# A fused transformer layer: the order of the last units, the place of the final sums, the spread of the scatters and the size of the stack loads

## The chip, the cores and the metric

The kernel runs on one core of a Trainium2 chip. Its engines are PE (TensorE, matmuls), DVE (VectorE), ACT (ScalarE), POOL (GpSimd) and SP (SyncE, which only issues transfers). Each follows its own list of instructions and waits for the others by semaphores. The metric is the device time of one execution in microseconds (us), the median of the runs; lower is better.

## What is computed

Eight sequences of 512 tokens with 128 features pass one attention layer with 16 heads of 8 features and page-wise causal masking, then a layer of one shared and eight routed experts with the best two of eight per token; each is followed by a sum with its input and a layer norm.

```python
q = (x @ wq).reshape(B, T, H, D)
lat = x @ w_down
k, v = (lat @ wk_up), (lat @ wv_up)                      # rope on q and k
scores = jnp.where(allowed, einsum('bqhd,bkhd->bhqk', q, k) * scale, min)
x = _layernorm(x + einsum('bhqk,bkhd->bqhd', softmax(scores), v).reshape(B, T, E) @ wo)
normed = x * rsqrt(mean(x * x) + 1e-08) * norm_weight
shared = maximum(normed @ sw1 + sb1, 0) @ sw2 + sb2
scores, idx = top_k(sigmoid(normed @ router_w.T), 2)     # weights: scores / their sum
routed = sum over the two experts e of weight * (maximum(normed @ ew1[e] + eb1[e], 0) @ ew2[e] + eb2[e])
x = _layernorm(x + shared + routed)
```

## The kernel before

Every engine's list is written by a program that walks through numbered steps, from `FIRST` (-52) to `LAST`. A step is only an order: no barrier stands between steps, and an engine runs ahead until one of its waits holds it. Tables of step numbers say when each piece of work is issued; `due(table, step, offset)` gives what falls on a step.

**Attention** takes 40 steps for a batch (`PER_B`), ten slots for each of four groups of heads. In a slot PE makes the scores twice. The first time (L617) DVE takes their maxima (L1024, L1026, L1029); these go through ACT (`mT`, L829) and SP (store L511, read back L515) to DRAM and back into the stacks, and 34 steps later (`LAG`) the scores are made again (L599) and ACT takes their exponentials (L817). For both, q and k of a batch must stand in SBUF as stacks of 63 rows in each half, in bf16 parts that together carry more digits. `PROJECT[b, s]` (s = 0 for q, 1 for k) is the step at which PE projects batch b (L708); DVE (L1060, L1064), POOL (L1330 to L1344) and ACT (L850) turn and split the result into three parts; SP stores them to `scr_qk` eleven steps later (L521; those of (0, 1) go from ACT, L853) and from `LOADS` on reads them back in pieces (`stack_piece`, L529, and L857 on ACT): 12 pieces of 8 rows of 8 KB for each (b, s). The constant rows of the stacks are laid by `place_rows` (L457 to L459) and `zero_rows` (L466), the transposed input by `load_xT` (L450), late constants by L541.

After a batch's last exponentials its finishing steps follow (`OFFSETS` and `BASE`, gathered in `FINISH`): heads, output projection, norm, router, choice of two experts, rank, row numbers. Then POOL writes its normed tokens into the rows of their experts by eight indirect transfers (`SCATTER`, L1398).

**Units.** From the step `END` (354) on, one unit of expert work is issued per step, each over 256 tokens: `shared` units, 16 in all, and `routed` units, 39 in all. PE makes the hidden values (L648 to L650), ACT adds the bias and takes the positive part (L804), PE multiplies by the second weights (L659). A shared unit ends with one DVE add into `x_tok` (L1248). For a routed unit SP loads the rows (`load_tile`, four units ahead), DVE copies weights and splits (L1239, L1259, L1271), works out row numbers (L1278 to L1292), scales the result (L1253, L1264), and POOL writes it to `ys_dram` by two indirect transfers (L1390). The first 17 routed units (`N_FULL`) are full tiles known without the last two batches; after these are scattered, DVE plans the other 22 (`plan_other_tiles`, L964 to L996, at step END + 14) and SP lays the pads. The order in which the units stand is a list: four shared units, then routed 0 to 16 with a shared one after every third, then routed 17 to 38, then the last seven shared.

**Final sums.** When all routed units have been written, SP loads for each batch the pair of its rows (L578), POOL adds the two (L1415), DVE adds them to `x_tok` (L1299) and takes the statistics (L1305 to L1311), POOL makes the reciprocal deviation (L1423, L1425), ACT applies it (L914), and SP stores the output (L583). Batch i's sum stands at step `SUMS + i`, its statistics at the step behind, POOL's and ACT's part at the second step behind. `BIAS` places eight adds of a bias on POOL.

## Time and profile before

| | |
|---|---|
| runs | 641.38, 636.59, 640.85 us; median 640.85 us |
| profiled execution | 626.03 us, of which the span of the core's instructions is 624.7 us |
| granted TensorE clock, mean | 0.914 of full speed |
| PE busy | 511.6 us (82%), 4180 instructions |
| DVE busy | 460.2 us (74%), 1294 instructions |
| ACT busy | 337.0 us (54%), 718 instructions |
| POOL busy | 294.8 us (47%), 315 instructions |
| DMA | 55.23 MB in 50929 packets, mean 88 GB/s |

Busy times of the engines overlap, so they don't add to the span. They are averages over stages: how a stage is bound is read from windows and from the timeline of that stage. A row of the timeline names an instruction's start, its duration and, in brackets, how long its engine stood idle just before it and what ended that; "issue" is a wait for nothing that the profile shows. Times of the trace count from the start of the span.

### The profile page before, as it was taken

To read this page: it belongs to the slowest core of one execution; us is meant where nothing else is said; L and a number is where in the kernel's file an instruction comes from. 1 tells how busy PE (TensorE), PEld (TensorE's weight loads), DVE (VectorE), ACT (ScalarE), POOL (GpSimd) and SP (SyncE) were. 2 spreads that over 40 slices of the span, in tenths; PEclk is the share of its full clock that TensorE was granted. 3 is DMA by queue.
4 is the path that set the end of the run, shared out by engine and by line. 5 is a ranking of instruction groups with operands and counts; after the bars stand their busy time and mean duration, and the time that the engine had idled before them with its cause. 6 is when DMAs were issued, how large, how long until landed. Compare 5 with 4: busy or idle time off the path is not lost.

```text
span 624.7 us, 12512 instructions
## 1 busy us (share of the span) xinstructions
PE 511.6 (82%) x4180; PEld 318.7 (51%) x4180; DVE 460.2 (74%) x1294; ACT 337.0 (54%) x718; POOL 294.8 (47%) x315
## 2 busy tenths in 40 slices
PE   5049699999898898898887877899839999999950
PEld 2013233434333334233342433899829999999950
DVE  4048789999889879899898844478805678878176
ACT  1000387777565656666766764655405555555445
POOL 6210222354482652844707265043464456766476
PEclk9565699999899989999999989799968999999985
DMA  5746323232413322323521501211322122221383
GB/s 122 155 98 145 101 78 94 80 89 62 124 54 90 99 82 71 89 63 102 148 84 32 161 30 48 69 41 50 108 73 57 56 73 77 70 70 59 101 232 101
DMA packets 50929, 55.23 MB, mean 88 GB/s; under 512 B 7874, under 2 KB 44498, under 8 KB 49330
## 3 DMA queue, kind: packets, MB, share of 16 engines
q1 hardware_dynamic: 45586, 43.69, 26.2%
q0 software_dynamic: 4544, 9.45, 4.6%
q10 hardware_dynamic: 736, 1.31, 0.9%
q8 instruction: 33, 0.54, 0.4%
q14 instruction: 30, 0.25, 0.1%
HBM read 34.98 MB, written 19.44 MB: 87 GB/s over the span
## 4 chain that ended last, share of the span: by engine, by line
PE 31%; DVE 30%; issue 12%; POOL 10%; DMA 7%; ACT 3%; SPq 3%; DVEq 2%; another core or an unknown queue 1%; ACTq 1%; POOLq 0%
PE psum L659 8%; POOL xs_dram L1398 5%; DVE mx L1026 4%; PE psum L635 4%; DMA scr_qk<-parts 4%; PE psum L708 3%; DVE mx L1024 3%; PE psum L599 3%; DVE mx L1029 2%; PE psum L650 2%; PE psum L649 2%; PE psum L648 2%; PE psum L617 2%; DVE w_cur L1271 1%; DVE y_out L1253 1%
## 5 line engine op out<-in xcount | busy, mean ns | idle before, releaser
L817 ACT ACTIVATE probs<-psum 128x512 f32<-128x512 f32 x320 | 175.7, 600 | 87.6 <-PE psum L599 84.5
L804 ACT ACTIVATE g_f<-psum,b1T 128x256 f32<-128x256 f32 x220 | 87.3, 477 | 62.6 <-PE psum L650 39.6
L1390 POOL DMA_INDIRECT ys_dram<-y_out,y_row x78 | 78.0, 1000 | 76.5 <-DVE y_out L1264 63.1
L617 PE MATMUL psum<-recycled 63*128 63x384 bf16 (+3 forms) x320 | 77.4, 325 | 35.8 <-DMA recycled<-scr_qk 21.7
L1398 POOL DMA_INDIRECT xs_dram<-xn,row_of x64 | 64.1, 1001 | 80.8 <-DVE xn L1213 64.8
L1024 DVE TENSOR_REDUCE mx<-psum 128x1 f32<-128x512 f32 x128 | 82.6, 681 | 22.8 <-PE psum L617 22.7
L635 PE MATMUL psum<-probs,v_aug 128*32 128x512 f32 (+3 forms) x1024 | 96.6, 452 | 0.0
L1026 DVE TENSOR_REDUCE mx<-psum 128x4 f32<-128x512 f32 x128 | 83.4, 679 | 11.2 <-PE psum L617 10.4
L599 PE MATMUL psum<-recycled 63*128 63x384 bf16 (+2 forms) x320 | 77.7, 309 | 6.4 <-DMA recycled<-scr_m 5.2
L659 PE MATMUL psum<-w_cur,g_f 128*128 128x128 f32 x624 | 77.4, 278 | 3.5 <-issue 2.8
L659 PEld LDWEIGHTS psum<-w_cur,g_f 128*128 128x128 f32 x624 | 74.2, 195 | 4.5 <-issue 3.6
L1330 POOL TENSOR_TENSOR turned<-turned,raw 128x512 f32<-128x512 f32 x15 | 19.1, 1272 | 86.7 <-DVE turned L1064 86.7
L617 PEld LDWEIGHTS psum<-recycled 63*128 63x128 bf16 x320 | 20.9, 96 | 68.2 <-issue 27.5
L1239 DVE CAST w_cur<-w_split 128x1024 fp32r x39 | 28.3, 725 | 36.5 <-remote 14.2
L599 PEld LDWEIGHTS psum<-recycled 63*128 63x128 bf16 x320 | 24.2, 95 | 50.0 <-ACT probs L817 20.4
L1029 DVE TENSOR_REDUCE mx<-psum 128x2 f32<-128x512 f32 x64 | 43.1, 687 | 8.8 <-issue 3.7
L648 PE MATMUL psum<-x_hi,w_cur 128*128 128x256 f32 x156 | 47.5, 305 | 1.7 <-issue 1.4
L617 PE MATMUL psum<-stack 63*128 63x384 bf16 (+2 forms) x192 | 43.5, 303 | 6.0 <-DVE mx L1024 1.8
L649 PE MATMUL psum<-x_lo,w_cur 128*128 128x256 f32 x156 | 44.2, 283 | 4.2 <-issue 4.2
L650 PE MATMUL psum<-x_hi,w_cur 128*128 128x256 f32 x156 | 44.2, 284 | 2.6 <-issue 2.6
L599 PE MATMUL psum<-stack 63*128 63x384 bf16 (+3 forms) x192 | 42.5, 309 | 2.2 <-DMA stack<-scr_m 1.4
L659 PE MATMUL psum<-recycled,g_f 128*128 128x128 f32 x256 | 32.8, 284 | 5.6 <-DVE attn L1089 5.6
(184 smaller groups left out, 954.7 us busy)
## 6 DMA issues: line engine op xcount, KB each, us to landing
recycled<-scr_qk SPq DMA_DIRECT2D x108, 64.0 KB
scr_qk<-parts SPq DMA_DIRECT2D x15, 384.0 KB, 4.2
x_in<-xs_dram SPq DMA_DIRECT2D x39, 132.0 KB
stack<-scr_qk SPq DMA_DIRECT2D x72, 64.0 KB
recycled<-in_L_ffn_ew SPq DMA_DIRECT2D x16, 256.0 KB, 4.7
recycled<-ys_dram SPq DMA_DIRECT2D x16, 256.0 KB, 4.9
xT<-in_L_attn_xT SPq DMA_DIRECT2D x8, 256.0 KB, 10.5
x_tok<-in_L_attn_x SPq DMA_DIRECT2D x8, 256.0 KB, 2.8
```

What stands on the lines that cost most here:

```text
L599: ins = mm(bank_of(*key)[:, at:at + T - kt * P], k_stack[b % NSTACK][rows, j, kt * P:(kt + 1) * P], q_stack[b % NSTACK][rows, j, kt * P:T] ...
L617: ins = mm(bank_of(*key)[:, at:at + width], q_stack[b % NSTACK][rows, j, qt * P:(qt + 1) * P], k_stack[b % NSTACK][rows, j, 0:width], star ...
L635: ins = mm(psum[VW * i:VW * (i + 1), PV_BANK, kt * P:T], v_aug[b % 2][:, 2 * kt + a, window:window + VW], probs[:, probs_at(G, s), c:c + w ...
L648: mm(dst, w[:, 0, at], xh, start=True, stop=False)
L649: mm(dst, w[:, 0, at], xl, start=False, stop=False)
L659: ins = mm(bank[:, j * P:(j + 1) * P], g_f[n % 2][:, t4, j * P:(j + 1) * P], w2[:, t4, :], start=(t4 == 0), stop=(t4 == HT - 1))
L804: ins = activate(g_f[n % 2][:, t4, :], psum[:, (2 * n + k) % 4, c * FT:(c + 1) * FT], ACT.Relu, bias=bias(t4))
L817: activate(probs[:, probs_at(X, sx), :], bank_of("exp", n), ACT.Exp, scale=SCALE).then_inc(s_a_done, 1)
L1024: ins = v.tensor_reduce(mx[b % 2][:, h, 6:7], bank, AXIS_X, ALU.max)
L1026: ins = v.tensor_reduce(mx[b % 2][:, h, 0:4], bank.rearrange("p (a k) -> p a k", k=P), AXIS_X, ALU.max)
L1390: g.indirect_dma_start(ys_dram, bass.IndirectOffsetOnAxis(y_row[u % NBUF][:, j:j + 1], 0), y_out[u % NBUF][:, j, :], None).then_inc(s_ys[u ...
L1398: g.indirect_dma_start(xs_dram, bass.IndirectOffsetOnAxis(row_of[:, k, b * QT + j:b * QT + j + 1], 0), xn[b % 2][:, j, :], None).then_inc( ...
```

## The change

Five parts of the schedule move; the matmuls and the values are the same.

1. **Stack loads.** The features of a head are ordered otherwise in `columns`, k's parts are stored in reverse order (`slot`), and so rows that stood apart in `scr_qk` stand together. Each (b, s) is loaded by six pieces of 24, 24, 16, 16, 8 and 8 rows in place of twelve of 8. The rows of stacks 1 and 2 and one load of xT are issued later.
2. **Projection of (1, 1)** stands at step -6 in place of 1.
3. **Order of the units.** Four shared units, routed 0 to 16 in a row, two shared ones, routed 17 to 38, then ten shared ones in place of seven.
4. **Final sums.** Batch b's sum, its statistics and POOL's part stand in one step, `FINAL[b]`, ACT's in the next. The first follows the last routed unit by five steps in place of six, and batch 7's stands two behind its second shared unit. POOL adds a pair one batch ahead.
5. **Scatters.** Batch 6's eight go from one step (END - 1) to one per step, END to END + 7; batch 7's eight from four steps to five (END + 14 to END + 18).

```diff
-TERMS = [(0, 0), (0, 1), (0, 2), (1, 0), (1, 1), (2, 0)]
+RUNS = [(0, 0, 3), (0, 1, 2), (0, 2, 1)]
...
+    PIECES = 2 * len(RUNS)
...
+    PROJECT[1, 1] = PROJECT[1, 0] + 6
...
     OFFSETS[B - 2] = (7, 8, 11, 13, 14, 14, 15, 16, 21, 21, 24, 25, 26, 28, 29, 29, 30, 30, 31,
-                      31, 32, 32, 33, 33, 34, 35, 39)
+                      31, 32, 32, 33, 33, 34, 35, 40)
...
-    SCATTER = {(b, n): FINISH["scatter", b] + (2 * n if b < B - 3 else n if b == B - 3 else 0 if b == B - 2 else n // 2)
+    SCATTER = {(b, n): FINISH["scatter", b] + (2 * n if b < B - 3 else 2 * n // 3 if b == B - 1 else n)
                for b in range(B) for n in range(TOPK * QT)}
...
     for u in range(N_FULL):
-        units += [("routed", u)] + ([("shared", 4 + u // 3)] if u % 3 == 2 else [])
+        units += [("routed", u)] + ([("shared", 4), ("shared", 5)] if u == N_FULL - 1 else [])
...
-    SUMS = END + place_of["routed", N_TILES - 1] + 6
+    SUMS = END + place_of["routed", N_TILES - 1] + 5
+    FINAL = {}
+    for b in range(B):
+        n = place_of["shared", 2 * b + 1]
+        FINAL[b] = max(SUMS + b, END + n + 2 if n >= N_EARLY else 0)
...
         def stack_piece(b, s, n):
 
             n, hp = divmod(n, 2)
-            i, r = b % NSTACK, HALF * hp + ROW_TERM + D * n
-            src = scr_qk[b, s].rearrange("c (h d j) t -> h c d (j t)", h=2, d=D)[hp]
-            return (q_stack, k_stack)[s][i][r:r + D, :, :].rearrange("d j t -> d (j t)"), src[TERMS[n][s]]
+            first = RUNS[n][s]
+            i, r = b % NSTACK, HALF * hp + ROW_TERM + D * sum(run[2] for run in RUNS[:n])
+            src = scr_qk[b, s].rearrange("(r h j) t -> h r (j t)", h=2, j=NP)[hp]
+            return ((q_stack, k_stack)[s][i][r:r + D * RUNS[n][2], :, :].rearrange("d j t -> d (j t)"),
+                    src[D * first:D * (first + RUNS[n][2])])
...
-                if step == LOADS[0, 0] + 2 * len(TERMS):
+                if step == LOADS[1, 0] + PIECES:
                     place_rows(1)
                     load_xT(2)
-                if step == 2:
+                if step == LOADS[1, 1] + PIECES:
                     place_rows(2)
...
-                i = step - SUMS
-                if 0 <= i < B:
-                    dve.wait_ge(s_ysum, i + 1)
-                    dve.wait_ge(s_y, place_of["shared", 2 * i + 1] + 1)
-                    v.tensor_tensor(x_tok[:, tiles_of(i), :], x_tok[:, tiles_of(i), :], y_pair[:, i, 0, :, :],
+                for b in due(FINAL, step):
+                    dve.wait_ge(s_ysum, b + 1)
+                    dve.wait_ge(s_y, place_of["shared", 2 * b + 1] + 1)
+                    v.tensor_tensor(x_tok[:, tiles_of(b), :], x_tok[:, tiles_of(b), :], y_pair[:, b, 0, :, :],
                                     ALU.add).then_inc(s_comb, 1)
-                if 0 <= i - 1 < B:
-                    b = i - 1
                     dve.wait_ge(s_comb, 9 * b + 1)
...
-                i = step - SUMS
-                if 0 <= i < B:
+                for b in due(FINAL, step):
                     pool.wait_ge(s_bias, B)
-                    pool.wait_ge(s_ysum, i)
-                    pool.wait_ge(s_frstd, 2 * (i - 2))
-                    pool.wait_ge(s_yin[i], 16 * TOPK)
-                    g.tensor_tensor(y_pair[:, i, 0, :, :], y_pair[:, i, 0, :, :], y_pair[:, i, 1, :, :], ALU.add
-                                    ).then_inc(s_ysum, 1)
-                if 0 <= i - 2 < B:
-                    b = i - 2
-                    of_b = slice(b * QT, (b + 1) * QT)
+                    for i in ((0, 1) if b == 0 else (b + 1,)):
+                        if i < B:
+                            pool.wait_ge(s_yin[i], 16 * TOPK)
+                            g.tensor_tensor(y_pair[:, i, 0, :, :], y_pair[:, i, 0, :, :], y_pair[:, i, 1, :, :],
+                                            ALU.add).then_inc(s_ysum, 1)
+                    of_b = tiles_of(b)
                     pool.wait_ge(s_fvar, b + 1)
-                    pool.wait_ge(s_ysum, min(i + 1, B))
-                    pool.wait_ge(s_frstd, 2 * b)
...
-    return (pair * 2 * (E // N_HEAD) + half * (E // N_HEAD) + d).transpose(1, 2, 0).ravel()
+    return (pair * 2 * (E // N_HEAD) + half * (E // N_HEAD) + d).transpose(2, 1, 0).ravel()
```

The rows below are instructions in the order of their engine's list, with line, output, input and shape; x12 means twelve alike in a row. At the start of the program SP's list before, from the store of (0, 0)'s parts to the first pieces of (1, 0):

```order
L521 DMA scr_qk<-parts 128x3x512
L529 DMA recycled<-scr_qk 8x4096 x12
L457 DMA stack<-const 3x8x512
L458 DMA stack<-const 12x8x512
L459 DMA stack<-const 12x8x512
L457 DMA stack<-const 3x8x512
L458 DMA stack<-const 12x8x512
L459 DMA stack<-const 12x8x512
L450 DMA xT<-in_L_attn_xT 128x512
L521 DMA scr_qk<-parts 128x3x512
L466 DMA stack<-const 3x8x512 x2
L529 DMA stack<-scr_qk 8x4096 x2
```

and the same place of the changed list:

```order
L534 DMA scr_qk<-parts 128x3x512
L542 DMA recycled<-scr_qk 24x4096 x2
L542 DMA recycled<-scr_qk 16x4096 x2
L542 DMA recycled<-scr_qk 8x4096 x2
L534 DMA scr_qk<-parts 128x3x512
L479 DMA stack<-const 3x8x512 x2
L542 DMA stack<-scr_qk 24x4096 x2
L542 DMA stack<-scr_qk 16x4096 x2
L554 DMA wo_sb<-in_L_attn_wo 128x128
L534 DMA scr_qk<-parts 128x3x512
```

The seven loads between the first pieces and the store of (1, 0) have moved behind the pieces of (1, 0), and the store of (1, 1) stands right behind the latter. In the middle, POOL's list before, from the scatters of batch 6 (the last eight of the first row) over the norm of batch 7 to those of batch 7 (L1398) between the writes of the routed units (L1390):

```order
L1398 DMA xs_dram<-xn,row_of 35072x132 x14
L1354 TENSOR_SCALAR rstd<-moments 128x4
...
L1371 TENSOR_TENSOR rms<-rms,minus_half 128x4
L1390 DMA ys_dram<-y_out,y_row 9216x128 x14
L1398 DMA xs_dram<-xn,row_of 35072x132 x2
L1390 DMA ys_dram<-y_out,y_row 9216x128 x2
L1398 DMA xs_dram<-xn,row_of 35072x132 x2
L1390 DMA ys_dram<-y_out,y_row 9216x128 x2
L1398 DMA xs_dram<-xn,row_of 35072x132 x4
L1390 DMA ys_dram<-y_out,y_row 9216x128 x18
```

and the scatters of batch 7 in the changed list, up to the end of the routed units without a bias add between:

```order
L1398 DMA ys_dram<-y_out,y_row 9216x128 x14
L1406 DMA xs_dram<-xn,row_of 35072x132 x2
L1398 DMA ys_dram<-y_out,y_row 9216x128 x2
L1406 DMA xs_dram<-xn,row_of 35072x132
L1398 DMA ys_dram<-y_out,y_row 9216x128 x2
L1406 DMA xs_dram<-xn,row_of 35072x132 x2
L1398 DMA ys_dram<-y_out,y_row 9216x128 x2
L1406 DMA xs_dram<-xn,row_of 35072x132
L1398 DMA ys_dram<-y_out,y_row 9216x128 x2
L1406 DMA xs_dram<-xn,row_of 35072x132 x2
L1398 DMA ys_dram<-y_out,y_row 9216x128 x10
```

The eight scatters stand in five rows in place of three, with two writes of a routed unit between each. Ahead of these rows the first row of the list has lost three scatters of batch 6 (x11 in place of x14); they stand between the writes of the first routed units, behind the norm. At the end DVE's list before closes with the sums of the last batches, of which only the first here follows an add of a shared unit:

```order
L1248 TENSOR_TENSOR x_tok<-psum,x_tok 128x256
L1299 TENSOR_TENSOR x_tok<-x_tok,recycled 128x512
L1305 BN_STATS f_stats<-x_tok 128x6 x4
L1308 BN_AGGR f_moments<-f_stats 128x2 x4
L1310 TENSOR_SCALAR f_rstd<-f_moments 128x4
L1311 TENSOR_SCALAR f_shift<-f_moments 128x4
L1299 TENSOR_TENSOR x_tok<-x_tok,recycled 128x512
L1305 BN_STATS f_stats<-x_tok 128x6 x4
L1308 BN_AGGR f_moments<-f_stats 128x2 x4
```

and in the changed list every one of the eight sums has this form, the last eight shared units' adds standing one ahead of each:

```order
L1259 TENSOR_TENSOR x_tok<-psum,x_tok 128x256
L1309 TENSOR_TENSOR x_tok<-x_tok,recycled 128x512
L1313 BN_STATS f_stats<-x_tok 128x6 x4
L1316 BN_AGGR f_moments<-f_stats 128x2 x4
L1318 TENSOR_SCALAR f_rstd<-f_moments 128x4
L1319 TENSOR_SCALAR f_shift<-f_moments 128x4
```

The sums have moved in among the shared units' adds, from behind them.

## Rows read from the trace of the kernel before

**Rows 1.** Busy time by windows: from:to, length, engines (instructions), granted clock, DMA share, GB/s

```profile
0.00:38.00 38.00, 9.26 (x16) 3.26 (x16) 8.23 (x16) 3.66 (x5) 13.58 (x17) 0.70 0.63 131
18.00:38.00 20.00, 0.09 (x2) 0.12 (x2) 0.00 (x0) 0.63 (x1) 3.35 (x4) 0.50 0.65 124
30.00:36.00 6.00, 0.00 (x0) 0.00 (x0) 0.00 (x0) 0.00 (x0) 0.00 (x0) 0.50 0.49 103
146.00:360.00 214.00, 189.09 (x1646) 77.40 (x1646) 189.60 (x473) 138.35 (x266) 107.20 (x118) 0.98 0.32 90
448.50:466.20 17.70, 8.99 (x59) 8.02 (x60) 4.97 (x20) 1.54 (x4) 13.60 (x14) 0.79 0.30 103
480.00:560.00 80.00, 78.92 (x685) 78.24 (x683) 62.05 (x212) 44.55 (x114) 49.93 (x48) 1.00 0.24 71
```

**Rows 2.** Groups by line of DVE, 480 to 560 us: count, busy us, mean ns

```profile
L1239 DVE CAST w_cur<-w_split 128x1024 fp32r x21 | 15.4, 733 | 12.3 <-issue 6.6 <-PE psum L650 5.8
```

**Rows 3.** Timeline of the start, of SP, ACT, PE, DVE and ACT

```profile
17.91 4.14 SPq L529 DMA_DIRECT2D recycled<-scr_qk  x12
19.03 4.30 ACTq L857 DMA_DIRECT2D recycled<-scr_qk  x12
37.91 0.61 PE L617 MATMUL psum<-recycled 63*128 63x512 bf16 x2 [21.67 <-DMA recycled<-scr_qk]
38.45 3.78 PE L708 MATMUL psum<-xT,wkv_sb 128*128 128x512 f32 x4
38.52 1.29 DVE L1024 TENSOR_REDUCE mx<-psum 128x1 f32<-128x512 f32 x2 [21.50 <-PE psum L617]
42.87 1.28 DVE L1024 TENSOR_REDUCE mx<-psum 128x1 f32<-128x512 f32 x2
59.88 0.59 ACT L829 ACTIVATE mT<-psum 24x512 bf16<-24x512 bf16 x1 [7.64 <-PE psum L683]
```

**Rows 4.** Chain that ended last, 60 to 75 us: start, us, what

```profile
64.12 2.92 DMA scr_m<-mT
...
71.08 2.48 DVE mx L1026 x4
```

**Rows 5.** Timeline of the middle, of POOL, PE and DVE around the scatters

```profile
379.70 0.96 POOL L1398 DMA_INDIRECT xs_dram<-xn,row_of  x1 [4.20 <-DVE xn L1213]
...
408.04 0.23 POOL L1354 TENSOR_SCALAR rstd<-moments 128x4 f32<-128x4 f32 x1 [18.07 <-issue]
...
392.31 3.76 PE L659 MATMUL psum<-recycled,g_f 128*128 128x128 f32 x16 [5.56 <-DVE attn L1089]
...
443.59 0.17 DVE L964 CAST region_end<-filled 128x8 uint32<-128x8 f32 x1
...
447.25 0.18 DVE L996 TENSOR_SCALAR table<-t_row 128x22 uint32<-128x22 f32 x1
...
456.49 0.28 PE L649 MATMUL psum<-x_lo,w_cur 128*128 128x256 f32 x1 [0.85 <-issue]
...
469.64 3.35 PE L659 MATMUL psum<-w_cur,g_f 128*128 128x128 f32 x16 [2.79 <-issue]
```

**Rows 6.** Timeline of the end, of DVE, ACT and POOL

```profile
603.01 0.41 DVE L1248 TENSOR_TENSOR x_tok<-psum,x_tok 128x256 f32<-128x256 f32 x1
...
605.86 0.69 DVE L1299 TENSOR_TENSOR x_tok<-x_tok,recycled 128x512 f32<-128x512 f32 x1
...
607.86 1.24 DVE L1311 TENSOR_SCALAR f_shift<-f_moments 128x4 f32<-128x4 f32 x1
...
617.49 4.86 ACT L914 ACTIVATE x_tok<-x_tok,f_shift,f_rstd 128x128 f32<-128x128 f32 x12 [1.60 <-POOL f_shift L1425]
...
619.31 1.01 POOL L1423 TENSOR_TENSOR f_rstd<-f_rstd,minus_half 128x4 f32<-128x4 f32 x1 [0.17 <-DVE f_shift L1311]
```

**Rows 7.** Windows, columns as in rows 1: two shared units at the end

```profile
592.20:598.60 6.40, 6.40 (x59) 6.40 (x58) 2.25 (x6) 3.14 (x9) 3.28 (x3) 1.00 1.07 282
```

**Rows 8.** Windows of DVE alone: from:to, length, DVE busy, clock, DMA share, GB/s

```profile
404.60:443.60 39.00, 31.22 (x123) 1.00 0.15 46
```

More of the change, by code:

```diff
@@ L63, in build @@
     ROW_TERM = PARTS
-    ROW_MASK = ROW_TERM + D * len(TERMS)
+    ROW_MASK = ROW_TERM + D * sum(n for _, _, n in RUNS)
+    PIECES = 2 * len(RUNS)
     DEPTH = ROW_MASK + N_MASK
@@ L520, in sync_program @@
                         sp.wait_ge(*pool_did("low", b, s))
[L521 to L522 removed]
+                        dma(scr_qk[b, s].rearrange("(c p) t -> p c t", c=PARTS), parts[s][:, :, :]).then_inc(s_store[s], 16)
+                for n in range(PIECES):
                     for b, s in due(LOADS, step, n):
@@ L909, in scalar_program @@
                     relu(n, lambda t4: b1T[:, bass.ds((expert + 1) * HT + t4, 1)])
-                b = step - SUMS - 2
-                if 0 <= b < B:
+                for b in due(FINAL, step, 1):
                     act.wait_ge(s_frstd, 2 * b + 2)
```

34 lines of the change are left out of this document (17 added, 17 removed).

## The prediction

> **What bounds the kernel now.** I read the busy time by windows first, to see which engine a stage waits for. In the steady state of attention (146 to 360 us) PE and DVE are each busy 189 of 214 us, and the change leaves the order of that work as it is, so I cost it at nothing. In the late units (480 to 560 us) PE is busy 78.92 of 80 us with DVE at 62.05 [rows 1]: there a unit costs its PE time, 78.92 / 21 = 3.76 us for a routed one (21 weight copies of L1239 lie in these 80 us [rows 2]), and the order of units matters only through what waits. What is left to win is where PE stands: the first 38 us (PE busy 9.26), 448.5 to 466.2 us (8.99 of 17.70) [rows 1], and all that follows the last shared unit.
>
> The timelines say why. At the start both queues issue 24 pieces of the first stacks from 17.91 us on, and the first max matmul (L617) runs at 37.91, after 21.67 us of waiting on their DMA; then the projection of (1,1) (L708, 3.78 us) stands between it and the rest [rows 3]. The chain of waits leads on over SP, busy with late constants, to the maxima's store at 64.12, although ACT had written mT by 59.88 + 0.59 = 60.47, and to the next scores at 71.08 [rows 3, 4]. In the middle POOL's scatters run in rows without pause while PE, ACT and DVE show waits marked "issue" [rows 5]. At the end PE is done, and the sums go one batch after another on DVE, each from its add (605.86) to the end of its f_shift (607.86 + 1.24): 3.24 us [rows 6].
>
> **The startup term.** The pieces keep their bytes (24 x 64 KB = 1.57 MB) but come as 12 transfers. Around them the rows of stack 1 and the load of xT move behind, as the SP rows show. The stretch 18 to 38 us moves 124 GB/s x 20 us = 2.48 MB [rows 1]. Lower bound of the gain in landing: only ACT's issue time halves, 4.30 / 2 = 2.2 us [rows 3]. By bytes: the pieces alone at 124 GB/s take 12.7 us in place of 20, so 7.3 us. By number: half the transfers in half the 20 us, 10 us. I take 8.5, between the last two, as the queue is never empty in the row. The projection of (1,1), moved to step -6, now runs in PE's idle 21.67 us; DVE's gap from 38.52 + 1.29 to 42.87, 3.1 us, closes [rows 3]; its store is issued earlier too and moves among the pieces, which the low bound covers. SP is late for the maxima by 64.12 - 60.47 = 3.6 us [rows 3, 4]: fewer pieces of (1,1) lie ahead, the twelve constants remain; I take 2 of it (0 to 3.6). Sum 8.5 + 3.1 + 2 = 13.6 us, with 5.3 as low end.
>
> **The tail term.** Now the end comes 624.7 - 603.01 = 21.7 us after the last shared unit's add (L1248). With one final sum behind each shared unit, only batch 7's remains: the add 0.3, sum to f_shift 2.2 (605.86 to 607.86, and a short f_shift), POOL 1.5 (1.01 from 619.31, its multiply, gaps), four of ACT's twelve activations 4.86 / 3 = 1.6, and 2.4 from 617.49 + 4.86 = 622.35 to the end: 8.0 us, so 13.7 won [rows 6]. The other seven are hidden by the PE work of the ten shared units, 3.2 us each (two of them fill PE's 6.40 us [rows 7]); a DVE cycle of 3.24 plus the add of 0.41 hardly fits into that, unless the 1.24 of f_shift holds a wait, and without that cover the 13.7 would be gone. The first sum follows the last routed unit by five units in place of six, so its rows have 3.2 us less to come back from memory. I subtract 1.2: 12.5 us. Ends: 13.7 with no backlog, 9 if a backlog of 4.7 (a 3.2 us unit and half a cycle) reaches the end.
>
> **The middle, four pieces.** (a) Batch 6's eight scatters run in a row from 379.70, 1.27 us each (like the 14 that fill 17.7 us [rows 1]); PE then waits 5.56 us for L659 at 392.31 [rows 5]. POOL isn't held to steps, so five still go in a row and three go behind the norm, in POOL's 18.07 us idle before 408.04 [rows 5]. Gain 3/8 of 5.56 = 2 us (0 to 3 x 1.27 = 3.8). (b) The routed units now follow each other without a shared one between. In 404.6 to 443.6 us DVE is busy 31.22 of 39 [rows 8]. A routed unit costs DVE 62.05 / 21 = 2.95 us, a shared one the 0.41 of L1248 [rows 1, 2, 6]. Five exchanged: 31.22 + 5 x 2.54 = 43.9 us, against PE's 39 + 5 x (3.76 - 3.2) = 41.8. DVE becomes the bound by 2 us without any idle, and by 9.9 if its 7.8 us idle stay; behind it PE waits for w_cur and x_lo. I take 3 lost (0 to 9.9). (c) DVE's plan of the other tiles, 443.59 to 447.43 [rows 5], had a shared unit behind it, now a routed one whose load queues on SP behind the pads: 2 lost (0 to the plan's 4). (d) In the slow stretch PE stands in nine rows marked "issue" from 456.49 to 469.64, together 11.0 us (the first and the last are shown), beside 14 scatters without pause in 448.5 to 466.2 us; L659 then takes 3.35 us, half of which (1.7) goes to the halved clock [rows 1, 5]. Afterwards batch 7's eight scatters are spread over five routed units that bring ten of their own, 18 in all. Unbroken, 18 would cost 4/14 x 11.0 = 3.1 more and the half clock again 1.7, together 5 lost; broken by the waits for each unit's y_out, up to 11 won. I take 4 won, just above the middle, because each pair of L1398 rows now has a unit's work to wait for. Sum of the middle: 2 - 3 - 2 + 4 = +1.
>
> **Sum.** 13.6 + 12.5 + 1 = 27.1 us. The profiled execution took 626.03 us, so 598.9 there; the runs' median is 640.85, 14.8 above it, a difference that I carry along unchanged: 613.75, said as 614 us.
>
> **A rule on pieces and engines.** While pieces are under way (30 to 36 us, with a store waiting among them) the DMA share is 0.49 at 103 GB/s [rows 1]: about half of the 16 engines work while 8-row pieces move. The Trainium skill, DMA: Bandwidth & Descriptors, section "Why a DMA increments its semaphore by 16 and not by 1", says that a transfer uses the largest number of engines, up to 16, that divides the slowest dimension of both sides. By that rule pieces of 24, 16 and 8 rows would use 12, 16 and 8 engines; the row of 0.49 agrees for 8, and no run so far shows the others.
>
> **Rivals.**
> R1, the pieces land no sooner, because the bytes set the time and the two stores of batch 1 move among them: 13.6 - 8.5 = 5.1, 640.85 - 18.6 = 622. For it: with pieces under way the DMA moved just 103 GB/s, and if the rate hangs on the 8 KB rows, only the traffic around them counts, and the store of (1,1) takes its place. Against: the share is 0.65 over the stretch, not full [rows 1].
> R2, DVE paces the routed run (9.9) and the slow stretch grows (5): with +2 and -2 the middle is -14.9, time 640.85 - 26.1 + 14.9 = 630. For it: DVE at 31.22 of 39 already. Against: late routed units run at PE's pace.
> R3, POOL's bursts no longer hold PE at all: the middle is 3.8 - 3 - 2 + 11 = 9.8, time 605. Against: five scatters are still in a row, and up to 18 in units 14 to 18.
> R4, all engines move the longer pieces, where 0.49 of them do now [rows 1]: the 80 of 96 rows in pieces of 24 and 16 take 0.49 of their time, the last 16 rows stay as they are, so the 12.7 us become 12.7 x (0.49 x 80 + 16) / 96 = 7.3, and the landing gains 12.7 in place of 8.5: 613.75 - 4.2 = 610. For it: the share. Against: how the engines divide a 24-row piece no row shows. By the rule of the Trainium skill above, the fullest engine would carry 4 rows for every 6 now, the pieces would take 8.5 us, and the time would be 611.
> R5, slower: POOL never catches up, and 14 scatters of units, batch 7's eight and eight between them run as 30 without pause, 30 x 1.26 = 37.8 us, with PE standing through all of it and 5 more at half clock. Less the 8.7 (17.7 - 8.99) and 5 of such loss now, 29.1 are lost net [rows 1]; 640.85 - 26.1 + 29.1 = 644. It decides from 34.8 us of standing on. Against: PE got 8.99 us of work done in 17.7 even in the present stretch.
>
> **How the numbers follow.** My forecast 0.42 (own range 606 to 622), R1 0.15, R2 0.15, R4 0.13, R3 0.11, R5 0.04. The forecast is the likeliest case; R4 lies inside its range. For 8 in 10 the range must reach into R2 and take R3 in part: 602 to 629. One per cent, 6.4 us, is about what a measurement of this kernel can tell from no change. Faster means below 634: all but R5 and the upper end of R2, 0.93; within 1%: 0.05; slower: 0.02, half of R5.
>
> **What would show it.** Right at the start: L617's first matmul near 29 us, no L708 between the first maxima, the first exponentials near 57.5. Right at the end: from the last L659 to the end of the span about 9 us in place of 22, with one sum per shared unit ahead of it. In the middle: the wait before the first hidden shared unit near 3.5 us, the "issue" waits after batch 7's scatters near 7 us together, DVE at over nine tenths in the routed run. It would be wrong if the first pieces still take 20 us, if PE shows waits for w_cur or x_lo in the routed run, or if the rows of scatters grow longer and PE's waits with them.

## The result and the profile after

The changed kernel takes 614.95 us (median of 10 runs, 612.6 to 621.06), the kernel before 635.2 us (10 runs, 628.54 to 641.38). The ratio is 0.9714, 95% interval 0.9674 to 0.9755, so some 18 us were won where 27 were forecast. (The ratio leaves out runs in the chip's slower state, so it is nearer to 1 than that of the two medians.) The profiled execution took 609.65 us with a span of 608.3, against 626.03 and 624.7. The time itself came out within 1 us of the 614 forecast, but by two errors that cancel, which is luck: the profiled execution was forecast at 598.9 and took 10.7 us more, and the 14.8 us carried along between it and the median were 9.2 over ten runs of the kernel before and 5.3 of the changed one.

Windows of the kernel before, then of the changed one, cut at the same four events: the first exponentials, the first hidden matmul of a shared unit, the last shared unit's add, the end. Columns as in [rows 1].

```profile
0.00:71.04 71.04, 34.18 (x91) 11.50 (x93) 32.44 (x59) 6.11 (x10) 21.94 (x25) 0.65 0.57 126
71.04:382.29 311.25, 279.60 (x2433) 112.99 (x2429) 268.71 (x656) 209.29 (x404) 144.83 (x161) 0.97 0.30 85
382.29:603.01 220.72, 197.79 (x1662) 194.21 (x1658) 143.28 (x513) 109.89 (x277) 112.69 (x112) 0.95 0.26 78
603.01:624.70 21.69, 0.00 (x0) 0.00 (x0) 15.78 (x68) 11.74 (x29) 15.38 (x18) 0.56 0.41 117
```

```profile
0.00:64.66 64.66, 35.79 (x91) 11.67 (x93) 32.45 (x59) 6.11 (x10) 21.81 (x25) 0.69 0.68 138
64.66:374.93 310.27, 279.51 (x2433) 113.81 (x2429) 267.79 (x656) 209.44 (x404) 144.81 (x161) 0.96 0.34 85
374.93:600.14 225.21, 204.73 (x1662) 200.47 (x1658) 154.81 (x567) 117.10 (x297) 121.04 (x126) 0.95 0.29 84
600.14:608.30 8.16, 0.00 (x0) 0.00 (x0) 2.60 (x14) 3.53 (x9) 2.43 (x4) 0.58 0.35 105
```

The end won 13.5 us (12.5 forecast) and the start 6.4 (13.6 forecast). The units lost 4.5 us where 1 was to be won: PE did the same 1662 matmuls but was busy 6.9 us longer with them. Attention won 1.0 us. Together the profiled execution misses its forecast by 7.2 (start) + 5.5 (units) - 1.0 (end) - 1.0 (attention) = 10.7 us.

The end, from the timeline of the changed kernel (DVE, POOL, ACT), answers to [rows 6]:

```profile
600.14 0.42 DVE L1259 TENSOR_TENSOR x_tok<-psum,x_tok 128x256 f32<-128x256 f32 x1
600.67 0.69 DVE L1309 TENSOR_TENSOR x_tok<-x_tok,recycled 128x512 f32<-128x512 f32 x1
...
603.03 1.01 POOL L1426 TENSOR_TENSOR f_rstd<-f_rstd,minus_half 128x4 f32<-128x4 f32 x1 [1.42 <-DVE f_shift L1319]
...
604.35 1.65 ACT L926 ACTIVATE x_tok<-x_tok,f_shift,f_rstd 128x128 f32<-128x128 f32 x4 [1.06 <-POOL f_shift L1428]
```

Only batch 7's sum stands behind the last add. The start, answering to [rows 3] and [rows 4] (SP, ACT's queue, PE, ACT):

```profile
18.17 2.29 SPq L542 DMA_DIRECT2D recycled<-scr_qk  x6
20.13 2.55 ACTq L870 DMA_DIRECT2D recycled<-scr_qk  x6
31.77 1.01 PE L630 MATMUL psum<-recycled 63*128 63x512 bf16 x3 [12.66 <-DMA recycled<-scr_qk]
50.59 0.59 ACT L842 ACTIVATE mT<-psum 24x512 bf16<-24x512 bf16 x1 [7.64 <-PE psum L696]
53.78 1.53 SPq L524 DMA_DIRECT2D scr_m<-mT  x1
60.73 1.62 SPq L528 DMA_DIRECT2D recycled<-scr_m  x2
64.66 3.05 ACT L830 ACTIVATE probs<-psum 128x512 f32<-128x512 f32 x6 [6.80 <-PE psum L612]
```

The first max matmul comes 6.1 us sooner, mT 9.3 us sooner (51.18 against 60.47), the first exponentials only 6.4: the store of the maxima is read back 60.73 - 53.78 = 6.95 us after its issue, where it took 67.05 - 64.12 = 2.93 before. The middle, answering to [rows 5] (POOL, PE, ACT; the last row is PE behind DVE's plan):

```profile
377.41 0.96 POOL L1406 DMA_INDIRECT xs_dram<-xn,row_of  x1 [0.30 <-issue]
378.75 0.65 PE L732 MATMUL psum<-ident,outT 128*128 128x128 f32 x4 [2.13 <-issue]
...
405.31 0.96 POOL L1398 DMA_INDIRECT ys_dram<-y_out,y_row  x1 [4.59 <-DVE y_out L1275]
...
407.84 0.96 POOL L1406 DMA_INDIRECT xs_dram<-xn,row_of  x1 [0.30 <-issue]
408.30 0.60 PE L756 MATMUL psum<-ident,xn 128*128 128x128 f32 x4
411.64 0.95 POOL L1406 DMA_INDIRECT xs_dram<-xn,row_of  x1 [0.30 <-issue]
412.50 0.50 PE L672 MATMUL psum<-w_cur,g_f 128*128 128x128 f32 x3 [1.04 <-issue]
413.93 1.88 PE L672 MATMUL psum<-w_cur,g_f 128*128 128x128 f32 x8 [0.92 <-issue]
414.05 0.60 ACT L882 ACTIVATE xnT<-psum 128x512 f32<-128x512 f32 x1 [6.36 <-remote]
...
445.49 0.45 PE L788 MATMUL psum<-ident,x_in 128*128 128x128 f32 x1 [3.49 <-DVE x_lo L1270]
```

Batch 6's five scatters end at 378.4, and PE goes on right behind. Its three late ones (399.27, 407.84 and 411.64) fall among the writes of the first routed units, so that six transfers stand without pause from 405.31 to 412.6. Over this PE stops inside a group of matmuls, and ACT gets PE's transposes (ended at 408.9) only at 414.05. Windows of the stop and of what follows it:

```profile
411.46:413.93 2.47, 0.51 (x5) 0.67 (x4) 0.00 (x0) 0.00 (x0) 0.95 (x1) 0.97 0.16 54
413.93:422.30 8.37, 8.25 (x46) 8.18 (x46) 6.37 (x23) 5.08 (x13) 2.87 (x3) 0.60 0.11 32
```

In the first, PE works for 0.51 of 2.47 us, DVE and ACT not at all, and the DMA share is 0.16. In the second PE is busy nearly throughout, but at a granted clock of 0.60, a mixture of the lower level (0.50 of full speed) and the full one.

### The profile page after: what moved, and what is told of

It reads as the page before. It is cut to its first block, busy times and chain, and to the rows that moved or that the text cites. A ratio compares the mean times of both kernels' runs of the same rounds, so it can differ in the third digit from the quotient of the medians.

```text
span 608.3 us, 12402 instructions
## 1 busy us (share of the span) xinstructions
PE 520.0 (85%) x4180; PEld 326.0 (54%) x4180; DVE 457.6 (75%) x1294; ACT 336.2 (55%) x718; POOL 290.1 (48%) x315
## 4 chain that ended last, share of the span: by engine, by line
PE 42%; DVE 29%; issue 10%; POOL 6%; DMA 5%; SPq 3%; ACT 2%; another core or an unknown queue 2%; DVEq 1%; ACTq 0%; POOLq 0%
PE psum L672 10%; PE psum L648 6%; DVE mx L1037 5%; PE psum L721 4%; PE psum L612 4%; DVE mx L1035 3%; PE psum L630 3%; PE psum L663 3%; PE psum L661 3%; PE psum L662 3%; DVE mx L1040 3%; POOL xs_dram L1406 2%; DMA scr_qk<-parts 2%; DMA scr_m<-mT 2%
## 5 line engine op out<-in xcount | busy, mean ns | idle before, releaser
L1398 POOL DMA_INDIRECT ys_dram<-y_out,y_row x78 | 76.2, 977 | 74.1 <-DVE y_out L1275 59.8
L1406 POOL DMA_INDIRECT xs_dram<-xn,row_of x64 | 64.0, 1000 | 80.4 <-DVE xn L1224 64.6
L630 PE MATMUL psum<-recycled 63*128 63x384 bf16 (+3 forms) x320 | 79.1, 332 | 26.2 <-DMA recycled<-scr_qk 12.7
L1035 DVE TENSOR_REDUCE mx<-psum 128x1 f32<-128x512 f32 x128 | 82.6, 682 | 13.7 <-PE psum L630 13.5
L672 PE MATMUL psum<-w_cur,g_f 128*128 128x128 f32 x624 | 81.6, 283 | 5.3 <-issue 5.2
L672 PEld LDWEIGHTS psum<-w_cur,g_f 128*128 128x128 f32 x624 | 77.6, 200 | 6.7 <-issue 6.7
L661 PE MATMUL psum<-x_hi,w_cur 128*128 128x256 f32 x156 | 49.0, 314 | 0.0
L1250 DVE CAST w_cur<-w_split 128x1024 fp32r x39 | 30.0, 770 | 22.1 <-PE psum L663 11.8
L662 PE MATMUL psum<-x_lo,w_cur 128*128 128x256 f32 x156 | 45.6, 292 | 0.0
L663 PE MATMUL psum<-x_hi,w_cur 128*128 128x256 f32 x156 | 45.6, 292 | 0.0
L913 ACT ACTIVATE x_hi<-psum 128x256 fp32r<-128x256 f32 x39 | 15.0, 385 | 54.2 <-PE psum L789 40.3
```

Source lines behind the costliest of these rows:

```text
L630: ins = mm(bank_of(*key)[:, at:at + width], q_stack[b % NSTACK][rows, j, qt * P:(qt + 1) * P], k_stack[b % NSTACK][rows, j, 0:width], star ...
L661: mm(dst, w[:, 0, at], xh, start=True, stop=False)
L662: mm(dst, w[:, 0, at], xl, start=False, stop=False)
L672: ins = mm(bank[:, j * P:(j + 1) * P], g_f[n % 2][:, t4, j * P:(j + 1) * P], w2[:, t4, :], start=(t4 == 0), stop=(t4 == HT - 1))
L1035: ins = v.tensor_reduce(mx[b % 2][:, h, 6:7], bank, AXIS_X, ALU.max)
L1398: g.indirect_dma_start(ys_dram, bass.IndirectOffsetOnAxis(y_row[u % NBUF][:, j:j + 1], 0), y_out[u % NBUF][:, j, :], None).then_inc(s_ys[u ...
```

## The experiments

This table has for each kernel the first exponentials, three stretches of the units (first shared unit to the first out-projection L672, from there to DVE's plan, from the plan to the last shared add) and their sum, all from the timeline of its profiled execution, its span, and the median of its runs with their number. A stretch of a kernel is that of one execution. Units in old order (*) have two shared ones more, and two routed ones less, ahead of the plan.

| kernel | first exp | to L672 | to plan | to last add | units | span | median (runs) |
|---|---|---|---|---|---|---|---|
| before | 71.0 | 10.0 | 51.3* | 159.4* | 220.7 | 624.7 | 635.2 (10) |
| changed | 64.7 | 6.6 | 57.9 | 160.7 | 225.2 | 608.3 | 614.95 (10) |
| e1 no spread | 65.3 | 7.9 | 51.9 | 160.8 | 220.6 | 611.4 | 611.85 (4) |
| e2 old order | 66.2 | 6.2 | 54.6* | 159.3* | 220.0 | 620.2 | 619.59 (4) |
| e3 constants late | 61.0 | 6.2 | 57.0 | 163.6 | 226.8 | 614.1 | 614.6 (4) |
| e4 and rows late | 58.4 | 6.2 | 57.0 | 160.6 | 223.8 | 614.1 | 615.06 (4) |
| e5 short pieces | 69.3 | 6.4 | 57.2 | 161.8 | 225.4 | 624.2 | 625.56 (1) |
| e6 projection late | 65.0 | 6.6 | 57.2 | 160.9 | 224.7 | 618.0 | 619.29 (1) |
| e7 only batch 6 spread | 64.7 | 6.6 | 58.0 | 162.4 | 226.9 | 611.3 | 615.14 (4) |
| e8 paced | 64.6 | 3.6 | 57.1 | 160.9 | 221.6 | 609.8 | 612.01 (4) |
| e9 all eight paced | 64.8 | 3.6 | 52.5 | 160.7 | 216.8 | 606.9 | 608.84 (4) |
| e10 start later | 57.7 | 6.6 | 58.0 | 160.9 | 225.5 | 614.1 | 615.4 (1) |
| e11 both | 57.6 | 3.6 | 52.4 | 160.9 | 216.8 | 602.3 | 608.47 (6) |
| e12 batch 7 one per unit | 58.3 | 3.6 | 52.4 | 167.6 | 223.5 | 613.6 | 611.88 (4) |

Spans can't be compared to 2 us, because of the attention stage. Its list is the same in e1 and e2 as in the changed kernel but for batch 6's scatters at its end, and nearly so in all the others, and yet it took 310.3 us in the changed kernel, 317.3 in e1 and 317.4 in e2. Windows of e1 and e2, from the first exponentials to the first shared unit (the changed kernel's stands above):

```profile
65.27:382.61 317.34, 285.48 (x2433) 114.69 (x2430) 269.50 (x656) 210.37 (x404) 146.50 (x163) 0.95 0.34 84
66.20:383.56 317.36, 289.96 (x2433) 118.63 (x2429) 268.32 (x656) 209.39 (x404) 144.55 (x161) 0.92 0.33 84
```

The same 2433 matmuls kept PE busy 279.5 to 290.0 us at a granted clock of 0.96 to 0.92. So a change of the start or of the units is read in its own stretch, and the runs judge only what is larger than some 5 us.

**e1, the scatters as before.**

```diff
-                      31, 32, 32, 33, 33, 34, 35, 40)
+                      31, 32, 32, 33, 33, 34, 35, 39)
...
-    SCATTER = {(b, n): FINISH["scatter", b] + (2 * n if b < B - 3 else 2 * n // 3 if b == B - 1 else n)
+    SCATTER = {(b, n): FINISH["scatter", b] + (2 * n if b < B - 3 else n if b == B - 3 else 0 if b == B - 2 else n // 2)
```

> The changed kernel with the scatters as before (batch 6's eight in one step, batch 7's two per step). Milestones of the changed kernel to compare with: first exponentials 64.66, first hidden shared unit 374.93, last shared add 600.14, span 608.3, so 225.2 us for the units and 8.2 us behind them. Theory (spreading won time, and what the middle lost comes from elsewhere): PE's wait at the first shared units goes from 2.1 back to about 5.6 us, and batch 7's scatters hold PE in one long stretch again, some 11 us against the 4 seen; the units take 233 to 236 us, the span 616 to 619. Rival (spreading only cut one long wait into several short ones, each with its own stretch of half clock, and won nothing): the units take 224 to 227 us, the span stays within 2 us of 608.3.

The theory fell: the units take 220.6 us, 4.6 less than with the scatters spread. The first stretch is 1.3 us longer, the second 6.0 shorter, the third equal. This is below the rival's range too, which had spreading win nothing; spreading lost. Windows of the second stretch, of the changed kernel and of e1:

```profile
381.52:439.42 57.90, 52.57 (x420) 51.40 (x420) 42.87 (x153) 30.08 (x75) 20.46 (x24) 0.93 0.20 61
390.50:442.37 51.87, 48.32 (x419) 47.35 (x420) 41.48 (x151) 30.20 (x75) 17.63 (x21) 1.00 0.23 65
```

PE's work is the same, but in the changed kernel it takes 4.3 us longer, at a granted clock of 0.93 in place of 1.00; only 1.8 of the 6.0 us are standing. So the lower clock behind the stop costs more than the stop. It is no chance of one execution: in all eight kernels in new order that leave three scatters of batch 6 among the first routed writes (the changed one, e3 to e8, e10) PE is busy 51.9 to 53.2 us in this stretch at 0.93 or 0.94, and in the four that don't (e1, e9, e11, e12) 48.3 at 1.00. Which stop is followed by a lower clock stays open: in e1 PE stood 2.28 us before 386.57 and 1.85 before 390.50, and ran at 1.00 on both sides of the latter. The ratio to the kernel before is 0.9742 (0.9633 to 0.9852), which the runs can't tell from the change's.

**e2, the units in their old order.**

```diff
-        units += [("routed", u)] + ([("shared", 4), ("shared", 5)] if u == N_FULL - 1 else [])
+        units += [("routed", u)] + ([("shared", 4 + u // 3)] if u % 3 == 2 else [])
```

> The changed kernel with the units in their old order (a shared one after every third routed one, seven last); final sums as in the change, so batch 7's follows three steps later behind the last shared unit. Theory (the middle lost its 4.5 us because the routed units stand in a row and DVE cannot follow them): the units take 219 to 222 us as before, the stretch behind the last shared add grows from 8.2 to about 15.5 us (three more sums of 2.4 us each), the span is 609 to 611. Rival (the order of the units costs nothing in the middle; the 4.5 us come from the halved clock after short waits): the units take 224 to 226 us, the span 614 to 617.

The units take 220.0 us as the theory said, and 16.6 us stand behind the last add in place of 8.2; the span was 9 us above what it gave, 7 of them by a longer attention stage (317.4 us). The ratio to before is 0.9837 (0.9737 to 0.9936). But the order alone is not what costs: e1 has the new order at 220.6. Behind the first L672 the units take 210.7 us before, 213.8 here (spread alone), 212.7 in e1 (new order alone) and 218.6 with both. What the order costs by itself are PE's waits for x_lo, one of the two parts into which DVE and ACT split a routed unit's rows; in the third stretch, of the kernel before and of e1 (us in all, times, longest):

```profile
PE psum L775 <- DVE x_lo L1259: 0.6, 1, 0.6
PE psum L788 <- DVE x_lo L1270: 7.7, 4, 3.5
```

Against them PE's waits marked "issue" fall there from 12.9 us before to 6.6 in e1. The longest of the x_lo waits is the one behind DVE's plan, 3.49 us in the changed kernel, and here, where a shared unit stands there, it is short. Timeline of PE in this kernel:

```profile
449.38 2.05 PE L672 MATMUL psum<-w_cur,g_f 128*128 128x128 f32 x16 [0.73 <-DVE w_cur L1282]
```

**e3 and e4, late constants and the rows of stack 2 behind the first trip of the maxima.** e3 has the second edit alone.

```diff
-                if step == LOADS[1, 1] + PIECES:
+                if step == 30:
                     place_rows(2)
                 for n in range(len(late)):
-                    if step == 4 + 2 * n:
+                    if step == 28 + 2 * n:
```

> The changed kernel with the twelve late constants issued from step 28 on in place of step 4, so behind the maxima's first trip through DRAM. Now SP issues the maxima's store at 53.78, 2.6 us after ACT wrote them (51.18), it lands 6.95 us later where it took 2.93 before, and the first exponentials come at 64.66. Theory A (SP's list is late): the store is issued at 51.2 and the first exponentials come 2.6 us sooner, at 62. Theory B (the transfers queued in front of the store set its landing): the store is issued at 51.2 but lands at 59 to 60.5 all the same, and the first exponentials come at 63 to 64.5.

> As the run before, and the constant rows of stack 2 (0.43 MB) are laid from step 30 on in place of 13, also behind the maxima's first trip. Theory A (SP's list alone): no more than another 0 to 1 us, first exponentials at 61 to 62. Theory B (transfers queued in front of the store): its landing takes 3 to 4.5 us in place of 6.95, the first exponentials come at 58.5 to 60, the span is 602 to 604.

In e3 the store is issued at 49.80, as soon as mT is there (49.77), and is read back at 57.13, 7.33 us later: its landing is not SP's. The exponentials come 11.3 us after mT in place of 13.5, 2.2 of the 2.6 us that SP was late, so theory A holds for the constants, which made SP late and no more. In e4 the trip is short again, and the exponentials come 7.0 us after mT, at 58.44, as theory B said for the rows of stack 2; the span, 614.1, is not the 602 to 604 that it gave. The other kernels agree: the trip takes 6.8 to 7.6 us wherever long pieces go with the rows of stack 2 ahead of it, and 2.2 to 3.3 in e4, e10, e11 and e12. SP's and ACT's timeline of e4:

```profile
51.46 0.29 SPq L524 DMA_DIRECT2D scr_m<-mT  x1
54.78 1.61 SPq L528 DMA_DIRECT2D recycled<-scr_m  x2
58.44 1.58 ACT L830 ACTIVATE probs<-psum 128x512 f32<-128x512 f32 x3 [0.34 <-PE psum L612]
...
70.49 0.39 SPq L524 DMA_DIRECT2D scr_m<-mT  x1
74.58 1.48 SPq L528 DMA_DIRECT2D recycled<-scr_m  x2
```

Windows from the store's issue to the reading back, of the kernel before, the changed one, e3 and e4:

```profile
64.12:67.05 2.93, 1.16 (x3) 0.28 (x3) 2.93 (x6) 0.63 (x1) 1.72 (x2) 0.86 0.24 64
53.78:60.73 6.95, 2.94 (x8) 0.41 (x6) 3.98 (x7) 0.63 (x1) 3.85 (x4) 0.75 0.59 111
49.80:57.13 7.33, 4.71 (x11) 1.56 (x10) 5.58 (x9) 0.63 (x1) 2.35 (x2) 0.73 0.56 99
51.46:54.78 3.32, 3.24 (x5) 1.18 (x4) 1.91 (x3) 0.00 (x0) 0.00 (x0) 0.50 0.35 86
```

While the store is on its way the DMA moves 0.77 MB in the changed kernel (111 GB/s x 6.95 us) and 0.73 in e3, but 0.19 before and 0.29 in e4. So what counts is not how many transfers stand in front of the store (before, short pieces and constants stood there up to 64.07) but what of them is still under way when it is issued.

6.2 us were won there, and 5.5 given back at once: batch 0's exponentials took 38.3 us in place of 32.8. The second trip makes 2.7 of it (4.1 us against 1.4), with constants and the pieces of the next stack issued up to 0.05 us ahead of it; where the rest went no run shows. The median did not move.

**e5, short pieces in the changed order.** Every run of rows is loaded in pieces of 8 again; the rows of stacks 1 and 2 keep their steps.

```diff
-RUNS = [(0, 0, 3), (0, 1, 2), (0, 2, 1)]
+RUNS = [(0, 0, 1), (1, 1, 1), (2, 2, 1), (0, 1, 1), (1, 2, 1), (0, 2, 1)]
```

> The changed kernel, but every stack is loaded by twelve pieces of 8 rows again; order, bytes and everything else as in the change. In the changed kernel the first pieces are issued from 18.17 and the first max matmul runs at 31.77, 13.6 us later (20.0 before). Theory (the length of the pieces, as predicted): 17 to 20 us again, first max matmul at 35 to 38. Rival (what left the stretch, the rows of stack 1 and the load of xT, brought the gain, the length nothing): 13 to 15 us, first max matmul at 31 to 33.5.

The rival holds: issued at 18.48, the pieces let PE go at 32.60, 14.1 us later against 13.6 with long ones and 20.0 before. Windows between issue and landing, of the kernel before, the changed one and e5:

```profile
17.90:37.90 20.00, 0.00 (x0) 0.03 (x1) 0.00 (x0) 0.63 (x1) 3.45 (x4) 0.50 0.65 125
```

```profile
18.20:31.80 13.60, 0.94 (x4) 0.14 (x4) 1.61 (x3) 1.26 (x2) 8.36 (x8) 0.61 0.80 175
```

```profile
18.50:32.60 14.10, 0.00 (x1) 0.04 (x2) 0.41 (x1) 1.26 (x2) 7.60 (x8) 0.54 0.56 155
```

Long pieces bring more engines to work (0.80 in place of 0.56), but the pieces' landing doesn't gain by them: the twelve kernels with long pieces take 12.5 to 14.4 us. The rest of the change brought the gain, 5.9 of the 6.4 us, and the loads that left the stretch, the rows of stack 1 and xT, are the likeliest part of it; the new places of the rows in `scr_qk` are in e5 as well, and no run parts the two. That the share is 0.56 with pieces of 8 rows and 0.80 with pieces of 24, 16 and 8 agrees with the rule of the Trainium skill (DMA: Bandwidth & Descriptors, "Why a DMA increments its semaphore by 16 and not by 1") that a transfer uses the largest number of engines, up to 16, that divides the slowest dimension of both sides, which makes 8 for the short pieces and 12, 16 and 8 for the long ones; the time that the rival R4 drew from that did not follow. Long pieces help later: here SP reaches the store of the maxima at 56.91, 4.9 us behind mT (2.6 with long ones), and the trip takes 8.4 us.

**e6, the projection of (1,1) at step 1.**

```diff
-    PROJECT[1, 1] = PROJECT[1, 0] + 6
```

> The changed kernel with the projection of (1,1) at step 1 as before. Theory (the 3.1 us of the prediction): from the first max matmul to ACT's end of mT 22.5 us in place of 19.4, as before. With it SP reaches the late constants later; the first exponentials come at 66 to 69 in place of 64.66. Rival (its store, which now moves among the first pieces, cost as much as it won): the first max matmul comes 2 to 3 us sooner than 31.77 and the first exponentials within 1 us of 64.66.

From the first max matmul (30.45) to mT (52.42 + 0.59) it takes 22.6 us again, 3.1 more than the 19.4 of the change, as said. Half of the rival holds as well: the first exponentials come at 65.01, 0.35 us later, for SP is late for mT in both (by 1.3 us here, 2.6 in the change), and the trip stays long (6.84). That the first matmul comes 1.3 us sooner shows nothing: it comes between 30.4 and 32.6 in the other kernels with long pieces. The 3.1 us are real, and nearly nothing of them reaches the exponentials.

**e7, only batch 6's scatters spread.**

```diff
-    SCATTER = {(b, n): FINISH["scatter", b] + (2 * n if b < B - 3 else 2 * n // 3 if b == B - 1 else n)
+    SCATTER = {(b, n): FINISH["scatter", b] + (2 * n if b < B - 3 else n // 2 if b == B - 1 else n)
```

> The changed kernel with batch 7's scatters as before (two per step over four steps), batch 6's spread as in the change. The units took 225.2 us in the changed kernel (226.8 and 223.8 in the two runs with a changed start) and 220.6 with no scatter spread. Theory (batch 7's scatters, drawn over more routed units that bring ten writes of their own, make the loss): 219.5 to 222 us. Rival (batch 6's three late scatters, which now stand in a row with the writes of the first routed units and make PE wait at 411 to 416 us, make the loss): 223.5 to 227 us.

The rival holds: 226.9 us. Batch 6's spread makes the loss; batch 7's wins no more than the 1.7 us between 162.4 and 160.7 in the third stretch.

**e8, batch 6's scatters paced by the units.**

```diff
                             pool.wait_ge(s_token, b + 1)
+                            if b == B - 2:
+                                pool.wait_ge(s_hid, 2 * (n + 1))
```

> The changed kernel, but POOL waits before batch 6's scatter n until PE has finished the hidden values of unit n, so that no five go in a row. Theory (scatters without pause hold PE back): the wait of 2.13 us ahead of the second shared unit and its matmuls at half clock are gone, from the first shared unit to the first L672 takes 4.0 to 5 us in place of 6.6; the units take 221 to 224 us. Rival (PE waits there for something else, a late semaphore of DVE or ACT): 6.2 to 7 us again.

The theory holds, beyond its numbers: 3.6 us in place of 6.6, with no wait ahead of the second shared unit. The second stretch keeps its 57.1, as the three late scatters stay where they were: ACT waits 6.38 us for PE's transposes here too (6.36 in the changed kernel).

**e9, all eight paced, ahead of the norm.** Two scatters per step from END on, each held until one more half of a unit's hidden values is done (`s_hid` counts the halves).

```diff
-    SCATTER = {(b, n): FINISH["scatter", b] + (2 * n if b < B - 3 else 2 * n // 3 if b == B - 1 else n)
+    SCATTER = {(b, n): FINISH["scatter", b] + (2 * n if b < B - 3 else 2 * n // 3 if b == B - 1 else n // 2 if b == B - 2 else n)
...
                             pool.wait_ge(s_token, b + 1)
+                            if b == B - 2:
+                                pool.wait_ge(s_hid, n + 1)
```

> The changed kernel, but all eight of batch 6's scatters stand ahead of batch 7's norm in POOL's list, each behind half a unit's hidden values, so that neither eight nor five go in a row and none is left among the first routed units' writes. Measured so far, first shared unit to first L672 and from there to the plan: 6.6 and 57.9 us in the changed kernel, 7.9 and 51.9 with no scatter spread, 3.6 and 57.1 with batch 6's paced but three left behind the norm. Theory (the burst costs the first stretch, the three late ones the second, each by itself): 3.5 to 4.5 and 51 to 53 us, the units 215.5 to 218 us. Rival (the waiting scatters hold up POOL's norm of batch 7 or the first routed rows, and the second stretch keeps its length): 3.5 to 4.5 and 56 to 58 us, the units 220 to 222.5.

Both halves of the theory hold: 3.6 and 52.5 us, the units 216.8. The second half needs no wait of POOL's, only that the three no longer stand behind the norm (e1 has 51.9). And not every row of scatters is broken: four go without a pause at 383.66 to 388.71, and PE doesn't wait. The same place as above, in PE's, ACT's and POOL's timeline of e9:

```profile
411.92 0.27 PE L756 MATMUL psum<-ident,xn 128*128 128x128 f32 x1
412.17 0.96 POOL L1398 DMA_INDIRECT ys_dram<-y_out,y_row  x1 [0.44 <-DVE y_out L1275]
412.55 0.60 ACT L882 ACTIVATE xnT<-psum 128x512 f32<-128x512 f32 x1 [1.25 <-PE psum L756]
```

ACT follows PE's transposes at once, and not 5 us later. PE's 1662 matmuls take 198.0 us again, so 6.8 of the 8.4 us that the units win over the changed kernel are PE's own work at a higher clock (0.98 in place of 0.95 over all units). Its runs, 607.35 to 609.9, lie all below 612.6, the fastest of the ten in the changed kernel's median, though not all below its profiled execution (609.65); the ratio to before is 0.9638 (0.9576 to 0.9700).

**e10, constants and rows behind both trips** (step 48 and step 50 in e4's diff).

> The changed kernel with the late constants from step 48 on and the rows of stack 2 from step 50 on, so behind both of the first batch's trips of the maxima. Measured so far, first exponentials and the first batch behind them: 64.66 and 32.8 us in the changed kernel, 58.44 and 38.3 us with these transfers behind the first trip only. Theory (the second trip was slowed there as the first was before): 57.5 to 59.5 and 32 to 34 us, so batch 1's exponentials start 5 to 7 us sooner than 97.5. Rival (the first batch is bound by the stacks and projections of batch 1, whenever it starts): 57.5 to 59.5 and 37 to 39 us.

The first half holds (57.68), the second doesn't: batch 0 took 37.4 us. The rival's number came, but not its reason alone: now the third trip is slow. SP's timeline:

```profile
86.50 0.40 SPq L524 DMA_DIRECT2D scr_m<-mT  x1
91.54 0.74 SPq L528 DMA_DIRECT2D stack<-scr_m  x1
```

5.04 us, where the changed kernel's third trip takes 1.4 (91.48 to 92.88). In front of it stand the constants and rows, some 0.7 MB issued from 72.54 on, and the next stack's pieces among them.

**e11, e9 and e10 together.**

> Both of the two kernels before at once. Theory (the two gains lie in different stages and add): first exponentials at 58 to 59.5, the units 215.5 to 218 us, the median 8 to 14 us below the changed kernel's 614.95, so 601 to 607. Rival (an earlier start is taken back in the attention stage, where DVE and PE are the bound at a changing clock): the median 609 to 612.

The profiled execution is the shortest of all (602.3), with 216.8 as expected and 57.56 a little better, but the median is 608.47, within 0.4 us of e9's: it lies between the theory's 601 to 607 and the rival's 609 to 612, and the runs can't tell this kernel from e9. Of the 7.1 us that the start wins, batch 0 takes back 4.3 (37.1 us in place of 32.8); whether the rest is lost later in attention (319.7 us in all) is not shown, for the profiled execution reaches the units 4.7 us sooner than e9's (377.2 against 381.9). The ratio to before is 0.9627 (0.9577 to 0.9678).

**e12, e11 with batch 7's scatters one per unit** (`n` in place of `2 * n // 3`).

> The kernel before, with batch 7's eight scatters one per unit over eight units (END + 14 to END + 21) in place of five. Theory (fewer of them between two units' writes leave POOL pauses, and PE's waits there shrink): PE's waits between the plan and the first late routed unit fall from about 6 us to 3, the units are 2 to 4 us shorter. Rival (POOL has three transfers of 1.27 us for each unit of 3.76 us and stays without pause, only longer, and the late tiles wait for the last scatter): the same or up to 3 us longer.

The rival holds and more: the units are 6.7 us longer, for the load of the first late tile waits for the last scatter. PE's timeline:

```profile
485.94 0.47 PE L788 MATMUL psum<-ident,x_in 128*128 128x128 f32 x1 [8.71 <-DMA x_in<-xs_dram]
```

## Why the prediction was right, and where it wasn't

**The end: right.** 13.7 less 1.2 was forecast, 13.5 measured. No backlog reached the end: DVE works without a pause from its first sum (581.22) to 597, behind PE, but a sum with its shared unit's add takes it 2.7 us (583.42 to 586.17 in the timeline), less than the 3.24 read before, and so it fits into a shared unit's 3.2 and the backlog is worked off. The 1.24 us of f_shift did hold a wait, as the prediction's "unless" had it: it is 0.16 here.

**The start: right in direction, half the size.** Two of the three terms failed. The first matmul gained 6.1 us, not 8.5; the step that failed is "By number: half the transfers in half the 20 us". By e5 the number and length of the pieces are worth nothing that shows, and the gain is the rest of the change there, likely the move of the other loads. That 5.9 is near the 7.3 by bytes is not that reckoning come true: the stretch moved 2.5 MB before (125 GB/s x 20.0 us) and 2.2 in e5 (155 x 14.1), not 1.57; at 125 GB/s the difference is 2.5 us, and the remaining 3.4 are the higher rate. The projection's 3.1 us were right to a tenth (e6). The third term had the wrong sign: SP was to be less late by 2 us and was by 1.0, but the trip behind it grew by 4.0, since the rows of stack 2, issued up to 45.0 in the kernel before, with the store at 64.12, are now issued from 46.18 to 48.34, with the store at 53.78 (e4 takes them away and has the short trip back). I had named SP as what is late and not asked what its transfers would collide with.

**The middle: +1 forecast, -4.5 measured.** (a) Five scatters in place of eight won 3.4 us up to the first L672 against the kernel before and 1.3 against e1, whose eight began 5.2 us ahead of the first shared unit, against 2.6 in the other two (2 forecast; the eight kernels with five in a row take 6.2 to 6.6 us). But "three go behind the norm, in POOL's 18.07 us idle" was the step that failed: they fell among the routed units' writes, as the list of the changed kernel already had them, and cost 5 to 6 us (57.9 against 51.9 in e1 and 52.5 in e9), four of them by the lower clock behind the stop, which the prediction had priced for batch 7's scatters and not for these. (b) DVE's bound in the routed run, 3 forecast: PE does wait for x_lo, as the prediction's sign of being wrong said, but up to the plan this costs nothing that shows (51.9 us in e1; 51.3 before, and two shared units there that are routed ones now, at 3.76 - 3.2 us each, make 52.4, an estimate from [rows 1] and [rows 7]). Behind the plan x_lo costs 7.7 us in e1 against 0.6, (c) included. (c) The plan with a routed unit behind it: 2 forecast, 3.49 against 0.73 in old order. (d) Batch 7's spread: 4 forecast, 0 to 1.7 measured (e1, e7). The "issue" waits behind the plan did fall, from 12.9 us to 4.9, but to 6.6 already by the new order in e1. The rival R2 had the sign of the middle, but its cause, DVE, is not the loss: e9 keeps the order and its x_lo waits (6.9 us behind the plan) and takes 216.8 us; R3, no burst holds PE, was out of reach of this change, and pacing reached its first half (e8, e9).

What stays open is why POOL's transfers without pause keep PE's signals from arriving; the runs show that PE's waits come with five to fourteen in a row and go where fewer stand together, not how. The queues that load instructions don't explain the stop at 411.46 as far as the trace shows: one packet of theirs in 406 to 408 us, none in 408 to 416. Nor do full DMA engines (share 0.16). What sets the clock behind a stop, and the spread of the attention stage, are open too.

## What to carry to other kernels

A step that is moved out of one stretch lands in front of something else: before moving constants and loads off a wait, look for the next small transfer on the path, and price its trip with the traffic in front of it. Spreading a burst by the order of an engine's list does little if that engine runs ahead; in the first stretch it took a wait on the consumer's progress (e8, e9), and the pieces must not fall into the next burst. Price a stop with the clock behind it: here the lower clock cost 4.3 us and the standing 1.8. Sums at the end are hidden fully where each can stand behind a unit that comes earlier.
